# Two layers of graph attention with layer norms: the last batch's normalisation in two parts

## The edit

In the last batch the statistics, roots, scale and shift, and normalisation are done once for tiles 0 to 5 and once for tiles 6 and 7, all of it on VectorE and ScalarE. Three stores (tiles 0 to 2, 3 to 5, 6 and 7) take the place of two. GpSimd's last work in the program becomes `o_low` of the last chunk. The other batches keep their order (`into_front` holds what stood in line before).

```diff
-    POOL_SHARE = 3
+    EARLY = NT - 2
@@ SyncE
-            sp.wait_ge(normed, B)
-            sp.dma_start(rows(out, B - 1)[:, 0:POOL_SHARE], h[:, 0:POOL_SHARE]).then_inc(stored, 16)
-            sp.wait_ge(normed_by_dve, 1)
-            sp.dma_start(rows(out, B - 1)[:, POOL_SHARE:NT], h[:, POOL_SHARE:NT]).then_inc(stored, 16)
-            sp.wait_ge(stored, 16 * (B + 1))
+            for n, tiles in enumerate((slice(0, EARLY // 2), slice(EARLY // 2, EARLY), slice(EARLY, NT))):
+                sp.wait_ge(normed_by_dve, n + 1)
+                sp.dma_start(rows(out, B - 1)[:, tiles], h[:, tiles]).then_inc(stored, 16)
+            sp.wait_ge(stored, 16 * (B + 2))
@@ GpSimd
                 if not last:
                     place(b + 1)
-                pool.wait_ge(shift_ready, b + 1)
-                pool.sem_inc(passed, 1)
-                for t in range(POOL_SHARE if last else NT):
-                    ins = pool.tensor_scalar(h[:, t, :], ...)
-                ins.then_inc(normed, 1)
+                    pool.wait_ge(shift_ready, b + 1)
+                    pool.sem_inc(passed, 1)
+                    for t in range(NT):
+                        ins = pool.tensor_scalar(h[:, t, :], ...)
+                    ins.then_inc(normed, 1)
@@ ScalarE
-            roots(B - 1)
+            for n, tiles in enumerate((slice(0, EARLY), slice(EARLY, NT))):
+                act.wait_ge(moments_ready, B + n)
+                act.activation(std[:, tiles], moments[:, tiles, 1], ACT.Sqrt, bias=eps[:, 0:1]).then_inc(std_ready, 1)
@@ VectorE
+                def normalise(tiles):
+                    dve.wait_ge(shift_ready, B if tiles[0] < EARLY else B + 1)
+                    for t in tiles:
+                        ins = dve.tensor_scalar(h[:, t, :], h[:, t, :], rstd[:, t:t + 1], shift[:, t:t + 1],
+                                                ALU.mult, ALU.add)
+                    ins.then_inc(normed_by_dve, 1)
+
+                def finish(b, stats_left):
+                    for t in stats_left[:EARLY - NT]:
+                        statistics(b, t)
+                    aggregate(b, range(EARLY))
+                    residual(NT - 2)
+                    statistics(b, NT - 2)
+                    scale_and_shift(b, slice(0, EARLY))
+                    output(SETS - 1)
+                    normalise(range(0, EARLY // 2))
+                    normalise(range(EARLY // 2, EARLY))
+                    residual(NT - 1)
+                    statistics(b, NT - 1)
+                    aggregate(b, range(EARLY, NT))
+                    scale_and_shift(b + 1, slice(EARLY, NT))
+                    normalise(range(EARLY, NT))
...
-            dve.wait_ge(shift_ready, B)
-            for t in range(POOL_SHARE, NT):
-                ins = dve.tensor_scalar(h[:, t, :], h[:, t, :], rstd[:, t:t + 1], shift[:, t:t + 1],
-                                        ALU.mult, ALU.add)
-            ins.then_inc(normed_by_dve, 1)
```

More of the change, by code:

```diff
@@ L724, in batch @@
                     place(b + 1)
-                pool.wait_ge(shift_ready, b + 1)
-                pool.sem_inc(passed, 1)
-                for t in range(POOL_SHARE if last else NT):
-                    ins = pool.tensor_scalar(h[:, t, :], h[:, t, :], rstd[:, t:t + 1], shift[:, t:t + 1],
-                                             ALU.mult, ALU.add)
-                ins.then_inc(normed, 1)
+                    pool.wait_ge(shift_ready, b + 1)
+                    pool.sem_inc(passed, 1)
+                    for t in range(NT):
+                        ins = pool.tensor_scalar(h[:, t, :], h[:, t, :], rstd[:, t:t + 1], shift[:, t:t + 1],
+                                                 ALU.mult, ALU.add)
+                    ins.then_inc(normed, 1)
             place(0)
@@ L852, in statistics, with scale_and_shift, aggregate @@
                 dve.bn_stats(stats[:, t, :], h[:, t, :]).then_inc(stats_ready, 1)
[L854 to L859, removed]
+            def scale_and_shift(n, tiles=slice(0, NT)):
+                dve.wait_ge(std_ready, n + 1)
+                dve.reciprocal(rstd[:, tiles], std[:, tiles]).then_inc(rstd_ready, 1)
+                dve.wait_ge(rstd_ready, n + 1)
+                dve.scalar_tensor_tensor(out=shift[:, tiles], in0=moments[:, tiles, 0], scalar=-1.0, in1=rstd[:, tiles],
                                          op0=ALU.mult, op1=ALU.mult).then_inc(shift_ready, 1)
-            def aggregate(b):
-                dve.wait_ge(stats_ready, at(b, NT, NT))
+            def aggregate(b, tiles=range(NT)):
+                dve.wait_ge(stats_ready, at(b, NT, tiles[-1] + 1))
                 dve.sem_inc(passed, 1)
-                for t in range(NT):
+                for t in tiles:
                     ins = dve.bn_aggr(moments[:, t, :], stats[:, t, :])
@@ L909, in residual, with into_front @@
                        .then_inc(h_ready, 1)
+                def into_front(b, stats_left):
+                    x1_low(b + 1, 0)
+                    x1_low(b + 1, 1)
+                    residual(NT - 2)
+                    output(SETS - 1)
+                    x1_low(b + 1, 2)
+                    x1_low(b + 1, 3)
+                    qk_low(b + 1, 0)
+                    qk_low(b + 1, 1)
+                    residual(NT - 1)
+                    for t in stats_left:
+                        statistics(b, t)
+                    qk_low(b + 1, 2)
+                    aggregate(b)
+                    qk_low(b + 1, 3)
+                    values(b + 1, 0)
+                    values(b + 1, 1)
+                    scale_and_shift(b)
+                    values(b + 1, 2)
+                    values(b + 1, 3)
+                    qk_low(b + 1, 4)
+                def normalise(tiles):
+                    dve.wait_ge(shift_ready, B if tiles[0] < EARLY else B + 1)
+                    for t in tiles:
+                        ins = dve.tensor_scalar(h[:, t, :], h[:, t, :], rstd[:, t:t + 1], shift[:, t:t + 1],
+                                                ALU.mult, ALU.add)
+                    ins.then_inc(normed_by_dve, 1)
+                def finish(b, stats_left):
+                    for t in stats_left[:EARLY - NT]:
+                        statistics(b, t)
+                    aggregate(b, range(EARLY))
+                    residual(NT - 2)
+                    statistics(b, NT - 2)
+                    scale_and_shift(b, slice(0, EARLY))
+                    output(SETS - 1)
+                    normalise(range(0, EARLY // 2))
+                    normalise(range(EARLY // 2, EARLY))
+                    residual(NT - 1)
+                    statistics(b, NT - 1)
+                    aggregate(b, range(EARLY, NT))
+                    scale_and_shift(b + 1, slice(EARLY, NT))
+                    normalise(range(EARLY, NT))
                 for i in range(STEPS + T_LAG):
@@ L926, in attention @@
                 output(SETS - 2)
[L927 to L951, removed]
+                stats_left = range((STEPS + T_LAG - 1 - S_LAG) // HG - (SETS - NT) + 1, NT)
+                if last:
+                    finish(b, stats_left)
+                else:
+                    into_front(b, stats_left)
             for f in range(XF):
```

## The program it belongs to

```python
def _L0_gnn_ref(x, adj, weight, bias):
    y = jnp.einsum('nm,bmd->bnd', adj, x)
    return jnp.einsum('bnd,do->bno', y, weight) + bias

def _L1_gnn_ref(x, adj, Wq, bq, Wk, bk, Wv, bv, Wo, bo):   # 8 heads of 32
    q, k, v = x @ Wq + bq, x @ Wk + bk, x @ Wv + bv         # each split into heads
    scores = jnp.einsum('bqhd,bkhd->bhqk', q, k) / jnp.sqrt(32.)
    scores = scores + (1.0 - adj)[None, None, :, :] * -1000000000.0
    attn = jax.nn.softmax(scores, axis=-1)
    out = jnp.einsum('bhqk,bkhd->bqhd', attn, v).reshape(b, n, d)
    return out @ Wo + bo

x = _layernorm(x + _L0_gnn_ref(x, adj, ...))
x = _layernorm(x + _L1_gnn_ref(x, adj, ...))
```

## The kernel as it stood

| what | before |
|---|---|
| median of 3 runs (range) | 1533.12 us (1531.53 to 1534.48) |
| the profiled execution's own time | 1535.31 us |
| its span | 1533.5 us |
| PE, DVE, ACT, POOL busy | 96%, 76%, 71%, 20% |
| last store (tiles 3 to 7, 640 KB) issued | 1525.84 us |
| first of the two last stores (tiles 0 to 2, 384 KB) issued | 1525.40 us |
| SyncE in its closing drain | 1530.1 us |
| all engines' closing semaphores | 1533.3 to 1533.5 us |

### Profiler output for the unedited kernel

One profiled execution on the slowest core, in us unless ns is written; L12 is line 12 of the kernel. 1 busy time (PEld: TensorE's weight loads), 2 busy tenths in 40 slices (PEclk: granted clock), 3 DMA queues, 4 the chain that ended last, 5 costly groups with the idle time before them and its releaser, 6 DMA issues.

```text
span 1533.5 us, 39894 instructions
## 1 busy us (share of the span) xinstructions
PE 1466.3 (96%) x15936; PEld 1234.6 (81%) x15936; DVE 1164.4 (76%) x2420; ACT 1094.1 (71%) x2002; POOL 307.4 (20%) x453
## 2 busy tenths in 40 slices
PE   7999997999999999999999989998999999999995
PEld 6888886788878887888788878887888788887884
DVE  5544345788778887888688868886888688878885
ACT  4221211799779976998599859985998689868985
POOL 5232420110022112211221022113201311132101
PEclk9999999999999999999999999999999999999998
DMA  6112223700081007200730063004500360026000
GB/s 209 56 55 86 79 82 102 173 2 2 2 206 44 2 3 185 65 2 2 164 85 2 2 144 106 2 2 116 134 2 2 78 172 2 2 58 164 1 3 28
DMA packets 64672, 100.65 MB, mean 66 GB/s; under 512 B 7536, under 2 KB 50160, under 8 KB 64496
## 3 DMA queue, kind: packets, MB, share of 16 engines
q1 hardware_dynamic: 59888, 85.61, 20.7%
q0 software_dynamic: 4608, 12.59, 3.9%
HBM read 31.07 MB, written 16.78 MB: 31 GB/s over the span
## 4 chain that ended last, share of the span: by engine, by line
PE 70%; SPq 5%; DMA 3%; DVE 3%; ACT 2%; issue 1%; POOL 0%; DVEq 0%
PE psum L1065 29%; PE psum L1040 18%; PE psum L1086 17%; SPq L623 5%; DMA q_parts<-probsT 3%; PE psum L1009 2%; PE psum L1000 2%; PE psum L977 1%; PE psum L1072 1%; DVE probsT L840 1%; DVE psum L874 1%; DVE stats L852 1%; DVE probsT L887 1%; ACT probs L796 0%; ACT probsT L748 0%
## 5 line engine op out<-in xcount | busy, mean ns | idle before, releaser
L874 DVE CUSTOM_DVE_ANT_0 psum<-psum,mask 128x1024 f32<-128x1024 f32 x512 | 628.9, 1228 | 141.8 <-issue 114.1
L796 ACT ACTIVATE probs<-psum,far 128x1024 f32<-128x1024 f32 x512 | 572.2, 1118 | 64.0 <-DVE far L874 54.3
L1065 PE MATMUL psum<-ident,probs 128*128 128x128 f32 x4096 | 544.8, 276 | 0.5
L1065 PEld LDWEIGHTS psum<-ident,probs 128*128 128x128 f32 x4096 | 483.9, 143 | 71.9 <-issue 25.0
L1040 PE MATMUL psum<-k_parts,q_parts 96*128 96x512 f32 x1024 | 374.3, 447 | 28.9 <-DMA q_parts<-probsT 23.1
L782 ACT ACTIVATE probsT<-psum 128x512 f32<-128x512 f32 x512 | 304.6, 595 | 53.7 <-PE psum L1065 51.1
L1086 PE MATMUL psum<-probsT,v 128*32 128x128 f32 x8192 | 276.7, 276 | 3.1 <-ACT probsT L789 3.1
L887 DVE COPY probsT<-psum 128x512 f32<-128x512 f32 x384 | 260.1, 677 | 3.3 <-PE psum L1065 3.3
L1086 PEld LDWEIGHTS psum<-probsT,v 128*32 128x32 f32 x8192 | 208.2, 109 | 45.8 <-issue 44.5
L1040 PEld LDWEIGHTS psum<-k_parts,q_parts 96*128 96x128 f32 x1024 | 157.4, 193 | 87.4 <-issue 55.4
L703 POOL TENSOR_TENSOR recip_wide<-recip,ones 128x128 f32<-128x128 f32 x128 | 51.1, 399 | 678.7 <-DVE recip L892 678.6
(11 more groups left out here) (90 smaller groups left out, 1601.0 us busy)
## 6 DMA issues: line engine op xcount, KB each, us to landing
q_parts<-probsT SPq DMA_DIRECT2D x96, 128.0 KB, 4.4
k_parts<-probsT POOLq DMA_DIRECT2D x96, 128.0 KB, 5.8
q_parts<-q_staged SPq DMA_DIRECT2D x96, 128.0 KB, 2.8
k_parts<-x SPq DMA_DIRECT2D x96, 128.0 KB, 2.7
xin<-in_x SPq DMA_DIRECT2D x8, 1024.0 KB, 6.4
x_rows<-h SPq DMA_DIRECT2D x8, 1024.0 KB, 8.4
x<-x_rows SPq DMA_DIRECT2D x8, 1024.0 KB, 7.4
h<-x_rows SPq DMA_DIRECT2D x8, 1024.0 KB, 5.9
```

Source lines behind the costliest of these rows:

```text
L796: act.activation(probs[:, i % 2], slot(i), ACT.Exp, bias=far[:, i:i + 1], scale=-1.0, accum_out=sums[:, i // HG, i % HG:i % HG + 1]).then_ ...
L874: dve.tensor_tensor_reduce(slot(i), slot(i), mask[:, i // HG % NT, :], 1.0, FAR, ALU.add, ALU.min, far[:, i:i + 1]).then_inc(masked, 1)
L1065: ins = pe.transpose(psum[:, ring_bank(kind, i), t * P:(t + 1) * P], probs[:, i % 2, kt * P:(kt + 1) * P], ident[:])
```

## Measured

New time over old: 0.9957, so close to no change.

| what | before | after |
|---|---|---|
| median of 9 runs each (range) | 1535.58 us (1531.53 to 1537.44) | 1530.03 us (1523.41 to 1531.23) |
| ratio, 95% interval | | 0.9957 (0.9941 to 0.9973) |
| profiled execution, its span | 1535.31 us, 1533.5 us | 1523.41 us, 1521.2 us |
| start of the last burst of 32 attention matmuls | 1516.84 us | 1510.72 us |
| from there to the end of the span | 16.66 us | 10.48 us |

The change made the kernel faster by 0.43% (from the ratio), about 6.6 us. The two profiled spans differ by 12.3 us, but half of that isn't the change's: the last burst started 6.12 us sooner in the profile after, and this lead is there in full at the burst that starts at 1467.08 us (1473.20 before), 40 us ahead of the first instruction that the change moves (statistics of one tile on VectorE at 1507.54).

The account below looks back on a forecast made before the run. The prediction took GpSimd's closing drain, not the last store (landing at 1526.5 us), to set the end: a drain ending between 1527.3 and 1528.7 us, span 5 to 6 us shorter, forecast 1527.8 us, range 1525.6 to 1530.4.

Parts of the forecast that it names:

- The stretch: Last 15 us of the kernel: TensorE has finished and a serial chain from the residual of tile 7 to the stores sets the end.
- The drain has a fixed length and the store is not what ends the kernel: Closing: GpSimd's drain keeps its length, ends between 1527.3 and 1528.7 us behind the store; span falls 5 to 6 us.
- the drain merely follows the last landing: Rival at the closing: GpSimd's drain follows the last store's landing, so only 3.4 us are saved; no separate chance given.
- The early normalisations: VectorE's 1.66 us gap before the last residual: six need about 2.7 us, putting tile 7's residual at 1521.5 instead of 1520.24.
- The delay of the last chunk: Before the residual of tile 7: the last chunk comes later by a small delay, about 0.2 us.
- The chain behind the last residual: From tile 7's residual to the first normalisation about 1.9 us instead of 3.01; then two normalisations, 0.9 us, ending near 1524.2.
- The last store: Issued near 1524.3 us, 256 KB on an empty queue, about 2.2 us; lands at 1526.5 against 1529.9, 3.4 us sooner.
- The way to a slower kernel: Early normalisations hold up GpSimd's low part 2 us or more, drain keeps to landing: about 1533.5 us; same 0.12, slower 0.02.

## Afterwards

### Why the prediction was right: the end belonged to GpSimd's drain

The main cause: the program ended when GpSimd's closing drain did, and that drain lasts 7.9 to 8.0 us behind GpSimd's last work. The change made GpSimd's last work the low part of the last output chunk (the subtraction `o_low`), so the drain's end moved from 16.5 to 10.3 us after the start of the last attention burst, and the end of the span from 16.7 to 10.5. That is 6.2 us, where the ratio of times, 0.9957 (0.9941 to 0.9973), is about 6.6. When a fill of 0.10 us on GpSimd was put behind the second shift of the changed kernel, with every store left as it was, 3.55 of these 6.2 us were lost again.

- **The outcome.** Forecast were 1527.8 us and 5.3 us saved; measured were 1530.03 us, inside the range of 1525.6 to 1530.4, and 5.6 us between medians. The time sits near the top of the range because the kernel before had a median of 1535.58 us over nine runs, and the forecast started from 1533.12, the median of three.
- **The stretch.** The prediction called the last 15 us a stretch in which TensorE has finished. TensorE's last six projection matmuls still ran in it (to 1520.20 us in the kernel before), and in the changed kernel the first six aggregates and the first square roots come ahead of the last burst. No term of the sum hung on this.
- **The drain has a fixed length and the store is not what ends the kernel.** Forecast with a rival, that the drain merely follows the last landing and only 3.4 us are saved. The fixed length held: 8.0 us behind the last work before, 7.9 after, 7.9 with the added fill, 7.9 with GpSimd relieved, while the gap between SyncE's finish and the drain's end went from 3.2 us to 1.4, 4.9 and -2.4. A drain that followed the landing would have kept that gap. The forecast left open whether the fixed length counts from the last work (8 us) or is the drain's own 9.85 us; it counts from the last work, as the drain itself took 8.52 us in the changed kernel.
- **The early normalisations.** The step "six need about 2.7 us and put the residual of tile 7 at 1521.5" was mis-sized. They took 2.16 us. The price came from five in 2.27 us, but those ran while GpSimd normalised three tiles beside them and took 0.41 to 0.64 us each; with GpSimd's share taken away and nothing else beside them, VectorE took eight in 2.67, 0.41 each (each begins before the one ahead of it has ended). The residual came 0.33 us later than before, not 1.26.
- **The delay of the last chunk.** Half of the 0.2 us forecast for it was not there: VectorE reached the last chunk 1.25 us after the start of the burst in both kernels, as the first reciprocal and shift (1511.63 to 1512.01 us) fitted into its wait for the burst. GpSimd's low part took 0.55 us beside the normalisations instead of 0.45, and that 0.1 us is all.
- **The chain behind the last residual.** Forecast were 1.9 us from there to the last two normalisations and 0.9 for these; measured were 2.03 and 0.73.
- **The last store.** Forecast 2.2 us for 256 KB on an empty queue; measured 2.1. SyncE had seen it land 8.9 us after the start of the burst against 13.3 before, 4.4 us sooner, where 3.4 were forecast. The last 1.4 us of that buy nothing, since the drain still ends later.
- **The way to a slower kernel.** The early normalisations would have had to hold up GpSimd's low part by 2 us or more; 0.1 us was measured.

Neither half of the change would have done this alone. Taking GpSimd's normalisations away without starting any early brought the tail to 12.8 us (time ratio 0.9971, 0.9959 to 0.9984): the store then sets the end. Normalising early, with one small fill on GpSimd at the end, gave 14.0 us (0.9983, 0.9971 to 0.9995): the drain sets it. Both together gave 10.5. The intervals of the three time ratios overlap, so their order rests on the tails.

### What to carry to other kernels

Read the closing rows before you price a tail: in all five kernels here the end was the later of SyncE's finish behind the last landing and GpSimd's closing drain, and an engine that looks idle at the end can be the one that is waited for. Where GpSimd has started DMAs, give its work near the end to another engine, so that its drain (8 us here) runs while others still work. Take the price of an instruction from a stretch in which its neighbours do what they will do after the change: in a row, a normalisation on VectorE took 0.45 us beside GpSimd's (five in 2.27) and 0.33 without (eight in 2.67).

### What the runs showed of the hardware

GpSimd's closing drain lasted 7.9 to 8.0 us behind GpSimd's last work in the four kernels in which GpSimd started DMAs (4,608 packets in the software queue of the page before), although its last DMAs were started over 100 us earlier (by 1376.7 us in the kernel before). With the copies given to SyncE, so that GpSimd started none, the drain ended with GpSimd's last work, to within 0.1 us. The first layer of the kernel before shows the same: GpSimd starts its first DMA at 265.37 us, and its drain at the end of that layer ends at 216.7 + 4.59 = 221.3 us, with its last work (216.64 + 4.62):

```profile
L96 POOLq DRAIN  x1: 4592/4592/4592, 216.7 to 216.7; - x1
```

The Trainium skill, in "DMA: Bandwidth & Descriptors", section "SWDGE vs HWDGE vs iDMA", says that for DMAs issued from GpSimd a program on GpSimd's own cores computes the descriptors; the traces agree in so far as that software queue is gone from the page once SyncE issues the copies. What the drain does in these 8 us stays open: the runs show its length and its condition only.

Where the early normalisations of the changed kernel ran beside GpSimd's subtraction, they did not hold it up for long: it took 554 ns against a median of 460 over the 16 of its kind. Normalisations on both engines at once slow each other more: in the kernel before GpSimd's last three took 0.82, 0.58 and 0.58 us against a median of 0.55, and VectorE's five took 0.41 to 0.64 us against 0.41 without GpSimd.

The body of the kernel, which the change leaves alone, varied more than the change is worth: spans of the same changed kernel went from 1521.2 us at a mean granted clock of 0.987 to 1529.1 us at 0.982. Why the clock differed between executions was not followed up.
